# Third attention of a four-layer model: low parts of the scores on GpSimd, four score buffers, and gates projected before queries and keys

## The chip, the core and the metric

The kernel runs on one core of a Trainium2 chip. The metric is the time of one execution on the device in microseconds (us). The engines are named TensorE (PE, and PEld for its weight loads), VectorE (DVE), ScalarE (ACT), GpSimd (POOL) and SyncE (SP).

## The reference, cut to what matters

The model has four layers, each an attention and a feed-forward part with a layer norm between stages. The change touches the third attention only, a gated linear attention over 8 sequences of 256 tokens, with 4 heads of 32 query and key channels and 64 value channels. In the reference it runs on chunks with a carried state; written as one product over the whole sequence, as the kernel computes it, it is:

```python
q, k, v, gate = x @ Wq, x @ Wk, x @ Wv, silu(x @ Wg)
g  = log_sigmoid(x @ Wgk + bgk) / 16          # one decay gate per token and head
G  = cumsum(g)                                # along the tokens
A  = (q @ k.T) * DK ** -0.5 * where(t >= s, exp(G[t] - G[s]), 0)
o  = rmsnorm(A @ v) * gnorm_w * gate
x  = layernorm(x + o @ Wo)
```

## The kernel before, in words

Every fp32 matrix product is made of three fp16 ones: a number is split into a high part (its fp16 rounding) and a low part (the rest, in fp16), and `products` (lines 933 to 938) adds high by high, high by low and low by high. So each tensor that goes into a product is read twice from PSUM: once by ScalarE, which writes the high part, and once by VectorE, which subtracts it.

The stage `l2_attn` has three blocks. Each engine has its own program in a block, in the order in which it is written, and engines meet only by semaphores (`wait_ge`). PSUM has 8 banks of 512 fp32 columns.

The first block, the set-up (lines 1294 to 1396): GpSimd clears `q_hi` and `q_lo`, where each head's channels stand among zeros (1296, 1297). TensorE projects queries and keys for four quarters of 512 tokens into banks 0 to 3 and 4 to 7, counting `qk_up`; then, once all four quarters are drained (`pe.wait_ge(qk_lo, NQ)`), sixteen tiles of 128 tokens of values with the decay gate's four columns, and of output gates, two banks a tile, counting `v_up`. ScalarE copies the high parts (1341 and 1342, then 1346) and applies Silu to the gates (1347). VectorE starts by scaling and splitting the output weights (1358, 928, 930), subtracts for the low parts of queries and keys (1366, 1367), adds the gate's bias (1371) and subtracts for the values (1372). When all tiles are through come the decay gates: minus the absolute value (1374), Exp and Ln on ScalarE (1349, 1351), the rest of the log-sigmoid and its split on VectorE (1381, 1383, 928, 930), their running sums on TensorE, as rows (1321) and as columns (1329), and the split of the rows into three bf16 parts (1354, 1389 to 1393) and the sign of the columns (1396).

The second block is the loop over 32 pairs (sequence, head), written by `pipeline` (899): eight steps by themselves, three turns of a hardware loop with eight steps each, and the last pairs' rest. In step k:
- TensorE makes the decay logits of pair k (1417, 1418, 1420), its scores (936 to 938), and the products of pair k-3's decayed scores with the values (936 to 938).
- ScalarE makes the decay `d` by Exp (1453), and the high part of pair k-1's decayed scores, `at_hi` (1458).
- VectorE multiplies scores by decay into `at` (1474) for pair k-1, and subtracts `at_hi` for the low part `at_lo` of pair k-2 (1478). `at` has two buffers, `at_hi` and `at_lo` have four.
- Once in four steps (a sequence is complete) ScalarE squares the outputs (1463), and VectorE sums the squares (1484) and multiplies the outputs by the gate (1486).

GpSimd has no part in this block. The third block normalises and projects the outputs, and a layer norm (lines 65 to 180) and the third mixture of experts follow.

## Time and profile before

| what | value |
|---|---|
| median of 3 runs | 1926.45 us (1925.19 to 1927.71) |
| the profiled execution's own time | 1922.14 us |
| its span, first to last instruction | 1920.2 us |
| busy TensorE, VectorE, ScalarE, GpSimd | 1695.8, 1502.7, 1266.0, 446.6 us |
| mean granted TensorE clock | 0.946 |
| third attention, set-up | 832.1 to 877.2 us |
| third attention, loop | 877.2 to 932.7 us |
| third attention, projection of the outputs | 933 to 949 us |

The page gives the busy time of each engine over the whole span and in 40 slices of 48 us. The third attention fills slices 18 and 19 (of 1 to 40) and a part of the 20th. In a timeline an instruction has its start, its duration and, in brackets, how long its engine had been idle ahead of it and what ended this. Durations of neighbours on one engine can overlap, since an instruction's last part runs beside the next one's first.

### The profile page before, as it was taken

The numbers are of one execution on the slowest core, as the hardware profiler recorded it, in microseconds if no ns is written. First come the engines' busy times: TensorE is split into PE (matmuls) and PEld (weight loads), VectorE is DVE, ScalarE is ACT, GpSimd is POOL, SyncE is SP. The second block draws the span as 40 slices with busy tenths as digits, with TensorE's granted clock in tenths as the row PEclk, the third lists the DMA queues.
The fourth block names the chain that finished last, engine by engine and source line by source line (L and its number), as shares of the span: only waits on it lengthen the run. The fifth ranks groups of instructions, "written<-read, shape, count | busy, mean of one in ns | idle before, by whom it ended". The sixth has DMA issues, their size and how long they took to land. (4 is left out here: it accounts for less than half of the span.)

```text
span 1920.2 us, 46210 instructions
## 1 busy us (share of the span) xinstructions
PE 1695.8 (88%) x16657; PEld 1061.1 (55%) x16662; DVE 1502.7 (78%) x3636; ACT 1266.0 (66%) x3367; POOL 446.6 (23%) x577
## 2 busy tenths in 40 slices
PE   5999978969879999947679999999969999999786
PEld 4999973437634444436444444444436666566453
DVE  4444457968779999977779999999967877788675
ACT  5666646846646655557558888888856666656675
POOL 1000000318411111110012222222214334435333
PEclk9999988979879999968879999999979999999998
DMA  2200005400034444200056666666610000000000
GB/s 82 89 4 4 4 13 213 171 1 2 2 100 167 167 158 156 100 0 1 1 197 230 234 222 226 230 232 222 226 64 23 14 10 23 23 1 1 1 10 15
DMA packets 52462, 174.76 MB, mean 91 GB/s; under 512 B 7377, under 2 KB 32977, under 8 KB 34897
## 3 DMA queue, kind: packets, MB, share of 16 engines
q1 hardware_dynamic: 51152, 170.69, 24.7%
q8 instruction: 107, 1.75, 0.4%
q10 hardware_dynamic: 1152, 1.90, 0.3%
q14 instruction: 51, 0.41, 0.1%
HBM read 168.05 MB, written 2.95 MB: 89 GB/s over the span
## 5 line engine op out<-in xcount | busy, mean ns | idle before, releaser
L864 DVE TENSOR_TENSOR ps<-ps,m_comb 128x512 f32<-128x512 f32 x520 | 363.4, 699 | 22.5 <-DMA m_comb<-m_shares 7.0
L849 DVE TENSOR_TENSOR m_hwlo<-ps,m_hwhi 128x512 f16<-128x512 f32 x520 | 354.0, 681 | 0.3
L825 ACT ACTIVATE m_hwhi<-ps 128x512 f16<-128x512 f32 x520 | 308.3, 593 | 20.4 <-DVE ps L864 19.0
L831 ACT ACTIVATE ps<-ps 128x512 f32<-128x512 f32 x388 | 225.8, 582 | 80.0 <-PE ps L781 79.7
L754 POOL CAST m_whi<-m_stage 128x256 f16<-128x256 f32 (+1 forms) x130 | 55.7, 428 | 899.0 <-PE ps L787 632.5
L781 PE MATMUL ps<-x_hi,m_whi 128*128 128x512 f16 x652 | 249.2, 382 | 9.8 <-DVE m_hwlo L849 5.9
L781 PE MATMUL ps<-x_lo,m_whi 128*128 128x512 f16 x652 | 248.9, 382 | 0.0
L781 PE MATMUL ps<-x_hi,m_wlo 128*128 128x512 f16 x652 | 248.8, 382 | 0.0
L463 DVE TENSOR_TENSOR rn_s_lo<-rn_s_full,rn_s_hi 128x32 f16<-128x32 f32 x512 | 98.7, 193 | 132.4 <-ACT rn_s_full L420 132.4
L787 PE MATMUL ps<-m_hwhi,m_whi 128*128 128x512 f16 x520 | 197.4, 380 | 0.3 <-DVE m_hwlo L849 0.2
L787 PE MATMUL ps<-m_hwlo,m_whi 128*128 128x512 f16 x520 | 197.3, 379 | 0.0
L787 PE MATMUL ps<-m_hwhi,m_wlo 128*128 128x512 f16 x520 | 197.3, 379 | 0.0
L365 PE MATMUL ps<-rn_s_hi,rn_weights 128*128 128x8 f16 x4080 | 186.5, 169 | 0.0
L418 ACT ACTIVATE rn_s_hi<-ps 128x32 f16<-128x32 f32 x512 | 101.3, 198 | 88.7 <-PE ps L382 48.6
L365 PEld LDWEIGHTS ps<-rn_s_hi,rn_weights 128*128 128x128 f16 x4080 | 149.0, 105 | 1.1 <-issue 1.1
L382 PE MATMUL ps<-rn_s_lo,rn_weights 128*128 128x8 f16 x2040 | 141.6, 175 | 1.0 <-issue 1.0
L831 ACT ACTIVATE m_h<-ps 128x512 f32<-128x512 f32 x132 | 78.8, 597 | 90.8 <-PE ps L781 90.8
L781 PEld LDWEIGHTS ps<-x_hi,m_whi 128*128 128x128 f16 x652 | 64.1, 98 | 93.1 <-issue 13.7
L781 PEld LDWEIGHTS ps<-x_hi,m_wlo 128*128 128x128 f16 x652 | 64.2, 98 | 78.3 <-issue 2.4
L781 PEld LDWEIGHTS ps<-x_lo,m_whi 128*128 128x128 f16 x652 | 64.1, 98 | 75.1 <-issue 1.6
L382 PEld LDWEIGHTS ps<-rn_s_lo,rn_weights 128*128 128x128 f16 x2040 | 101.6, 110 | 1.2
L420 ACT ACTIVATE rn_s_full<-ps 128x32 f32<-128x32 f32 x512 | 97.8, 191 | 0.0
(460 smaller groups left out, 3977.6 us busy)
## 6 DMA issues: line engine op xcount, KB each, us to landing
m_comb<-m_shares SPq DMA_DIRECT2D x128, 1024.0 KB, 5.1
m_stage<-in_m_w SPq DMA_DIRECT2D x97, 128.0 KB, 4.6
m_stage<-in_m_w SPq DMA_DIRECT2D x33, 192.0 KB, 4.7
kept_lj_w<-in_lj_w SPq DMA_DIRECT2D x6, 1024.0 KB, 5.1
kept_lq_w<-in_lq_w SPq DMA_DIRECT2D x1, 1600.0 KB, 8.6
kept_la_w<-in_la_w SPq DMA_DIRECT2D x1, 1280.0 KB, 5.8
rn_rows<-in_L_attn_rows SPq DMA_DIRECT2D x4, 256.0 KB, 4.6
rn_xs<-rn_xn_hi SPq DMA_DIRECT2D x32, 32.0 KB, 2.0
```

Source lines behind the costliest of these rows:

```text
L365: nc.tensor.matmul(sums[:, c, :], wt[:, n, :], s_hi[:, prev, n * B:(n + 1) * B], start=False, stop=False, skip_group_check=True)
L382: last = nc.tensor.matmul(sums[:, c, :], at_hi[:, n, :], s_lo[:, prev, n * B:(n + 1) * B], start=False, stop=(c == GP - 1), skip_group_che ...
L418: nc.scalar.activation(s_hi[:, t % (2 * K), g * W:(g + 1) * W], slot(g, t), ACT.Tanh)\
L420: nc.scalar.activation(s_full[:, g, t % 2, :], slot(g, t), ACT.Tanh).then_inc(full_done[g], 1)
L463: nc.vector.tensor_tensor(s_lo[:, t % (2 * K), cut], s_full[:, g, t % 2, :], s_hi[:, t % (2 * K), cut], ALU.subtract).then_inc(lo_done[g], 1)
L754: nc.gpsimd.tensor_copy(w_hi[:, s, :], stage[:, s, :]).then_inc(split_hi, 1)
L781: last = nc.tensor.matmul(out, a[:, s, cols], b[:, cut], start=(a is w_hi and b is x_hi), stop=(a is w_lo))
L787: last = nc.tensor.matmul(acc[k % NQ], a[:, k // NQ % UB, COLS - P:COLS], b[:, k % HB, :], start=False, stop=False, skip_group_check=True)
L825: nc.scalar.activation(hw_hi[:, k % HB, :], weighted(k), ACT.Copy).then_inc(hi_done, 1)
L831: nc.scalar.activation(acted(k), ps[:, 4, :] if gated else bank(k), func).then_inc(act_done, 1)
L849: nc.vector.tensor_tensor(hw_lo[:, k % HB, :], weighted(k), hw_hi[:, k % HB, :], ALU.subtract)\
L864: nc.vector.tensor_tensor(weighted(k), bank(k), comb[:, s, n * QW:(n + 1) * QW], ALU.mult)\
```

## The change

In the set-up, TensorE, ScalarE and VectorE take the sixteen tiles of values and gates first, and the four quarters of queries and keys after them, each into banks as they come free. The decay gates' arithmetic stands on ScalarE and VectorE between the first quarter and the other three. One table set that holds both Exp and Ln is loaded by hand ahead of the Exp. The factor 1/16 goes into the two VectorE instructions around the logarithm, which saves a third. In the loop, GpSimd makes the low part `at_lo` of the decayed scores in place of VectorE, and `at` has four buffers in place of two.

```diff
--- before.py
+++ after.py
@@ -1299,20 +1299,21 @@
 
             @block.tensor
             def _(pe):
-                for n in range(NQ):
-                    x = [t[:, n * QW:(n + 1) * QW] for t in (S.x_hi, S.x_lo)]
-                    products(nc, ps[:, n, :], W_Q, x)
-                    products(nc, ps[:, 4 + n, :], W_K, x).then_inc(qk_up, 1)
                 for i in range(NT):
                     x = [t[:, i * P:(i + 1) * P] for t in (S.x_hi, S.x_lo)]
                     a = 2 * (i % 4)
-                    if i < 4:
-                        pe.wait_ge(qk_lo, NQ)
-                    else:
+                    if i >= 4:
                         pe.wait_ge(v_done, i - 3)
                     products(nc, ps[:, a, 0:HV + H], x, W_V)
                     products(nc, ps[:, a + 1, 0:HV], x, W_G).then_inc(v_up, 1)
-                pe.wait_ge(log_s, 6)
+                for n in range(NQ):
+                    x = [t[:, n * QW:(n + 1) * QW] for t in (S.x_hi, S.x_lo)]
+                    pe.wait_ge(v_done, NT - 3 + n // 2)
+                    products(nc, ps[:, n, :], W_Q, x)
+                    pe.wait_ge(v_done, NT - 1 + n // 2)
+                    products(nc, ps[:, 4 + n, :], W_K, x).then_inc(qk_up, 1)
+                pe.wait_ge(qk_lo, 3)
+                pe.wait_ge(log_s, 5)
 
                 g2 = g_hi, g_lo
                 for a, right in enumerate((tri[:, 0:T], tri[:, T:T + P])):
@@ -1332,23 +1333,28 @@
 
             @block.scalar
             def _(act):
-                act.wait_ge(zero_s, 2)
-                for n in range(NQ):
+                def parts(n):
                     cut = slice(n * QW, (n + 1) * QW)
                     act.wait_ge(qk_up, n + 1)
                     for h in range(H):
                         r = slice(h * DK, (h + 1) * DK)
                         nc.scalar.activation(q_hi[r, h, cut], ps[r, n, :], ACT.Copy)
                     nc.scalar.activation(k_hi[:, cut], ps[:, 4 + n, :], ACT.Copy).then_inc(qk_hi, 1)
+
                 for i in range(NT):
                     act.wait_ge(v_up, i + 1)
                     a = 2 * (i % 4)
                     nc.scalar.activation(v_hi[:, i, :], ps[:, a, 0:HV], ACT.Copy)
                     nc.scalar.activation(gate[:, i, :], ps[:, a + 1, 0:HV], ACT.Silu).then_inc(v_high, 1)
+                act.wait_ge(zero_s, 2)
+                parts(0)
                 act.wait_ge(z_s, 1)
+                nc.scalar.preload_act_table_set("natural_log_exp_and_others")
                 nc.scalar.activation(e[:], za[:], ACT.Exp).then_inc(e_s, 1)
                 act.wait_ge(e_s, 1)
                 nc.scalar.activation(lg[:], e[:], ACT.Ln, bias=S.one).then_inc(e_s, 1)
+                for n in range(1, NQ):
+                    parts(n)
                 act.wait_ge(zero_s, 3)
                 act.wait_ge(rows_up, 1)
                 nc.scalar.activation(G_rows[0:96, :], ps[0:96, 2, 0:T], ACT.Copy).then_inc(rows_s, 1)
@@ -1358,13 +1364,14 @@
                 nc.vector.tensor_scalar(wo[:], wo[:], norm_w[:, 0:1], None, ALU.mult).then_inc(log_s, 1)
                 dve.wait_ge(log_s, 1)
                 split_on(dve, log_s, 2, wo_hi[:], wo_lo[:], wo[:])
-                for n in range(NQ):
+                def parts(n):
                     cut = slice(n * QW, (n + 1) * QW)
                     dve.wait_ge(qk_hi, n + 1)
                     for h in range(H):
                         r = slice(h * DK, (h + 1) * DK)
                         nc.vector.tensor_tensor(q_lo[r, h, cut], ps[r, n, :], q_hi[r, h, cut], ALU.subtract)
                     nc.vector.tensor_tensor(k_lo[:, cut], ps[:, 4 + n, :], k_hi[:, cut], ALU.subtract).then_inc(qk_lo, 1)
+
                 for i in range(NT):
                     a = 2 * (i % 4)
                     dve.wait_ge(v_high, i + 1)
@@ -1375,15 +1382,17 @@
                                                op1=ALU.min).then_inc(z_s, 1)
 
                 dve.wait_ge(z_s, 1)
-                nc.vector.tensor_scalar(z[:], z[:], 0.0, None, ALU.min).then_inc(z_s, 1)
+                nc.vector.tensor_scalar(z[:], z[:], 0.0, 1.0 / 16, ALU.min, ALU.mult).then_inc(z_s, 1)
+                parts(0)
                 dve.wait_ge(z_s, 2)
                 dve.wait_ge(e_s, 2)
-                nc.vector.tensor_tensor(z[:], z[:], lg[:], ALU.subtract).then_inc(log_s, 1)
+                nc.vector.scalar_tensor_tensor(out=z[:], in0=lg[:], scalar=-1.0 / 16, in1=z[:], op0=ALU.mult,
+                                               op1=ALU.add).then_inc(log_s, 1)
                 dve.wait_ge(log_s, 3)
-                nc.vector.tensor_scalar(z[:], z[:], 1.0 / 16, None, ALU.mult).then_inc(log_s, 1)
-                dve.wait_ge(log_s, 4)
                 by_row = [t[:].rearrange("p a (b h) -> p b a h", b=B) for t in (g_hi, g_lo)]
-                split_on(dve, log_s, 5, by_row[0], by_row[1], z[:].rearrange("p (b a) h -> p b a h", b=B)).then_inc(log_s, 1)
+                split_on(dve, log_s, 4, by_row[0], by_row[1], z[:].rearrange("p (b a) h -> p b a h", b=B)).then_inc(log_s, 1)
+                for n in range(1, NQ):
+                    parts(n)
                 dve.wait_ge(rows_s, 1)
                 two, third = slice(0, 64), slice(0, 32)
                 nc.vector.tensor_tensor(G_rest[two, :], ps[two, 2, 0:T], G_rows[two, :], ALU.subtract).then_inc(rows_s, 1)
@@ -1400,7 +1409,7 @@
             *(f"lh_{n}" for n in ("gs_up", "sc_up", "exp", "at", "hi", "lo", "o_up", "sq", "og")))
         U = 2 * H
         with (nc.sbuf_tensor("lh_d", [P, 2, PAIRS], F32) as d,
-              nc.sbuf_tensor("lh_at", [P, 2, PAIRS], F32) as at,
+              nc.sbuf_tensor("lh_at", [P, 4, PAIRS], F32) as at,
               nc.sbuf_tensor("lh_athi", [P, 4, PAIRS], F16) as at_hi,
               nc.sbuf_tensor("lh_atlo", [P, 4, PAIRS], F16) as at_lo,
               nc.Block(no_gpsimd_drain=True) as block):
@@ -1455,13 +1464,22 @@
                     if live(j, k - 1, B * H):
                         wait(act, at_s, j, k, U)
                         wait(act, o_up, j, k - 4, U)
-                        nc.scalar.activation(at_hi[:, (k - 1) % 4, :], at[:, (k - 1) % 2, :], ACT.Copy).then_inc(hi_s, 1)
+                        nc.scalar.activation(at_hi[:, (k - 1) % 4, :], at[:, (k - 1) % 4, :], ACT.Copy).then_inc(hi_s, 1)
                     if k % H == 3 and live(j, k - 4, B * H):
                         b = (k - 4) // H
                         wait(act, o_up, j, H * (b + 1), U)
                         wait(act, og_s, j, b - 1, 2)
                         nc.scalar.activation(sq[:, b % 2, :], ps[:, 4 + b % 2, :], ACT.Square).then_inc(sq_s, 1)
                 pipeline(act, B * H, 4, step, U)
+
+            @block.gpsimd
+            def _(pool):
+                def step(j, k):
+                    if live(j, k, B * H):
+                        wait(pool, hi_s, j, k + 1, U)
+                        nc.gpsimd.tensor_tensor(at_lo[:, k % 4, :], at[:, k % 4, :], at_hi[:, k % 4, :],
+                                                ALU.subtract).then_inc(lo_s, 1)
+                pipeline(pool, B * H, 0, step, U)
 
             @block.vector
             def _(dve):
@@ -1470,13 +1488,9 @@
                         c = (k - 1) % 2
                         wait(dve, exp_s, j, k, U)
                         wait(dve, sc_up, j, k, U)
-                        wait(dve, lo_s, j, k - 2, U)
-                        nc.vector.scalar_tensor_tensor(out=at[:, c, :], in0=ps[:, 2 + c, 0:PAIRS], scalar=DK ** -0.5,
+                        wait(dve, lo_s, j, k - 4, U)
+                        nc.vector.scalar_tensor_tensor(out=at[:, (k - 1) % 4, :], in0=ps[:, 2 + c, 0:PAIRS], scalar=DK ** -0.5,
                                                        in1=d[:, c, :], op0=ALU.mult, op1=ALU.mult).then_inc(at_s, 1)
-                    if live(j, k - 2, B * H):
-                        wait(dve, hi_s, j, k - 1, U)
-                        nc.vector.tensor_tensor(at_lo[:, (k - 2) % 4, :], at[:, k % 2, :], at_hi[:, (k - 2) % 4, :],
-                                                ALU.subtract).then_inc(lo_s, 1)
                     if k % H == 3 and live(j, k - 4, B * H):
                         b = (k - 4) // H
                         wait(dve, sq_s, j, b + 1, 2)
```

## Rows read from the trace of the kernel before

**Rows 1.** Timeline, VectorE, ScalarE, TensorE in the set-up: start us, us, engine, line, names, [idle before].
```profile
832.11 7.07 DVE L1358 TENSOR_SCALAR kept_lg_wo<-kept_lg_wo,kept_lg_norm 128x256 f32<-128x256 f32 x1 [0.96 <-PEq L51]
...
839.54 0.42 DVE L930 TENSOR_TENSOR lg_wolo<-kept_lg_wo,lg_wohi 128x256 f16<-128x256 f32 x1
...
839.07 2.39 ACT L1341 ACTIVATE lg_qhi<-ps 32x512 f16<-32x512 f32 x4 [9.40 <-POOL lg_qlo L1297]
...
850.10 0.60 ACT L1342 ACTIVATE lg_khi<-ps 128x512 f16<-128x512 f32 x1
...
842.10 2.79 DVE L1366 TENSOR_TENSOR lg_qlo<-ps,lg_qhi 32x512 f16<-32x512 f32 x4 [2.13 <-ACT lg_khi L1342]
...
855.10 0.69 DVE L1367 TENSOR_TENSOR lg_klo<-ps,lg_khi 128x512 f16<-128x512 f32 x1
...
855.85 0.40 PE L936 MATMUL ps<-kept_lg_hi,x_hi 128*128 128x260 f16 x1 [15.99 <-DVE lg_klo L1367]
```

**Rows 2.** Timeline of the value and gate tiles, and of VectorE behind the last one.
```profile
857.11 0.42 PE L936 MATMUL ps<-kept_lg_hi,x_hi 128*128 128x260 f16 x1
...
862.28 0.27 PE L936 MATMUL ps<-kept_lg_hi,x_hi 128*128 128x260 f16 x1
...
868.78 0.27 PE L938 MATMUL ps<-kept_lg_hi,x_lo 128*128 128x256 f16 x1
...
869.86 0.41 DVE L1372 TENSOR_TENSOR lg_vlo<-ps,lg_vhi 128x256 f16<-128x256 f32 x1
```

**Rows 3.** Timeline of the gate chain and the loop's first product.
```profile
869.77 1.28 ACT L1349 ACT_TABLE_LOAD   x1
...
871.34 1.28 ACT L1351 ACT_TABLE_LOAD   x1
...
872.63 0.35 ACT L1351 ACTIVATE lg_l<-lg_e,epsilons 128x64 f32<-128x64 f32 x1
...
875.44 0.42 DVE L1389 TENSOR_TENSOR lg_Grest<-ps,lg_Grows 64x256 f32<-64x256 f32 x1 [1.40 <-ACT lg_Grows L1354]
...
877.19 0.37 PE L1417 MATMUL ps<-lg_Grows,kept_lg_pick 128*128 128x256 bf16 x1 [2.00 <-PEq L1287]
```

**Rows 4.** Timeline of one period of the loop.
```profile
893.79 0.60 ACT L1463 ACTIVATE lg_sq<-ps 128x512 f32<-128x512 f32 x1
...
894.57 0.69 DVE L1484 TENSOR_REDUCE lg_ms<-lg_sq 128x512 f32 x1 [0.86 <-ACT lg_sq L1463]
...
895.77 0.55 DVE L1474 SCALAR_TENSOR_TENSOR lh_at<-ps,lh_d 128x384 f32<-128x384 f32 x1
...
896.47 0.28 PE L936 MATMUL ps<-lg_qhi,lg_khi 128*128 x1 [0.85 <-DVE lh_at L1474]
...
898.76 0.28 PE L1417 MATMUL ps<-lg_Grows,kept_lg_pick 128*128 128x256 bf16 x1
...
900.38 0.60 ACT L1463 ACTIVATE lg_sq<-ps 128x512 f32<-128x512 f32 x1
```

**Rows 5.** Windows: stretch, its us, busy us (instructions) of PE, PEld, DVE, ACT, POOL, clock, DMA.
```profile
843.00:844.00 1.00, 0.00 (x0) 0.00 (x0) 0.99 (x2) 0.98 (x3) 0.00 (x0) 0.92 0.00 0
...
860.00:861.00 1.00, 1.00 (x7) 0.71 (x6) 0.87 (x4) 0.59 (x2) 0.00 (x0) 0.55 0.00 0
```

**Rows 6.** Groups of the loop by line: busy us, mean ns, idle before.
```profile
L1478 DVE TENSOR_TENSOR lh_atlo<-lh_at,lh_athi 128x384 f16<-128x384 f32 x32 | 17.6, 549 | 0.1
```

**Rows 7.** Waits of the loop: who waited for whom, us in total, times, longest.
```profile
ACT lh_athi L1458 <- DVE lh_at L1474: 9.3, 7, 1.9
```

**Rows 8.** Timeline of GpSimd and VectorE in the second mixture of experts.
```profile
604.49 0.91 POOL L756 TENSOR_TENSOR m_wlo<-m_stage,m_whi 128x384 f16<-128x384 f32 x1
...
604.51 0.70 DVE L864 TENSOR_TENSOR ps<-ps,m_comb 128x512 f32<-128x512 f32 x1
```

**Rows 9.** Timeline of the loop: a copy of the high part, and its low part's use.
```profile
902.99 0.52 ACT L1458 ACTIVATE lh_athi<-lh_at 128x384 f16<-128x384 f32 x1 [1.06 <-DVE lh_at L1474]
...
904.85 0.19 PE L936 MATMUL ps<-lg_vhi,lh_athi 128*128 x1
```

## The prediction

> **What bounds the kernel now.** The page says TensorE 88%, VectorE 78%, ScalarE 66% busy, but these are averages over the whole model. The diff touches one stage, the third attention, which runs from 832 to 950 us, so I read the timeline of that stretch engine by engine, and after it the waits of the loop. It falls into two blocks: a set-up from 832.1 to 877.2 us, and a loop over 32 (sequence, head) pairs from 877.2 to 932.7 us.
>
> In the set-up, three things line up one behind the other. First, GpSimd's two big memsets hold the stage up: VectorE's first instruction, a 128x256 multiplication, starts with them and shows 7.07 us, and ScalarE starts its first query copy at 839.07, when the second memset is over [rows 1]. Second, the query and key quarters are drained: ScalarE needs 839.07 to 850.70 for four quarters, 2.9 us each (2.39 of query copies and 0.5 of key); VectorE needs 842.10 to 855.79, 3.42 us each. TensorE sits idle for 15.99 us, as it may start on the value tiles only when the last quarter is drained [rows 1]. Third come sixteen value and gate tiles, then the decay gates, and the loop starts at 877.19 [rows 2, 3]. No work but the drain itself fills the TensorE hole, and the gate chain has nothing beside it.
>
> In the loop one period is four heads. Squares start at 893.79 and at 900.38 [rows 4], 6.59 us apart; there are eight squares, and the periods between the first seven are like this one, 6.4 to 6.6 us each. The chain inside one period: square 893.79, VectorE's reduction at 894.57 after 0.86 us of idling for it, the gated output behind it, the next scores at 895.77, TensorE's next score product at 896.47, which had waited for them, then two further steps of TensorE (the last decay of the period at 898.76), and the next square at 900.38 [rows 4].
>
> **The change, part by part.**
> *Order of the set-up.* The first four tiles need no free bank, so TensorE starts them at 832.1, under the memsets. Cold, a tile takes 855.85 to 857.11, 1.26 us [rows 1, 2], so four are through by 837.2. The fifth waits for VectorE's first tile, and VectorE is held by the memsets as before, until 839.96 (0.42 us from 839.54) [rows 1]. Its tile work is a small addition and a 0.41 us subtraction [rows 2], so bank 0 is free at about 840.5. From there twelve tiles remain. Warm, ten tiles took from 862.28 to 868.9, 0.66 us each [rows 2]. Is TensorE warm? The granted clock is 0.92 on the mean in 843 to 844 [rows 5], so it was the higher level until 4 us after the last quarter's products; the engine has an idle gap of only 3.3 us now, but was busy for less at the higher level before it. I take it cold, and 4.6 us until it rises again: after 855.85 the clock was 0.55 on the mean from 860 to 861, so it rose 5.0 us behind the first tile's start [rows 5]. 4.6 us are 3.7 tiles, the other 8.3 take 5.5 us: the last tile ends at 840.5 + 4.6 + 5.5 = 850.6. If it stays warm: 840.5 + 12 x 0.66 = 848.4.
>
> The quarters follow at once, since their banks come free in the meantime (VectorE ended the last tile 1.2 us behind its last product [rows 2], and the first quarter's key product starts 0.66 us behind it, so at worst 0.6 us are waited for, on the last bank only, by a later quarter). Six products of 512 columns are twice the columns of a tile: 1.3 us. So the first quarter is there at 851.9. From there the critical chain is: ScalarE drains quarter 0 (2.9), loads one table (1.28), takes Exp and Ln (869.77 to 872.98 were 3.21 us with two loads of 1.28 in them [rows 3], so 0.65 without), drains quarter 1 (2.9): 859.6. VectorE then drains quarters 1 to 3, 3 x 3.42 = 10.3: 869.9. Its part for quarter 0 (from 854.8 to 858.2) and the shortened gate arithmetic (about 0.8 us) fit before 859.6, with 0.6 to spare. TensorE's row sums wait for quarter 2 of the drain at 866.5, and the round trip by TensorE and ScalarE was 1.40 us of VectorE's idling [rows 3], so they are ready under quarter 3: that wait is gone. From the first rest of the rows (875.44) to the first product of the loop (877.19) were 1.75 us [rows 3]; these stay. Loop start: 869.9 + 1.75 = 871.65, against 877.19: **5.5 us gained**. Bounds: 7.7 when the clock stays; 3.5 when the clock comes back 3 us later than I take it, or hand-offs that I set at nothing add up.
>
> *Tables.* Before, Exp and Ln each had a load, and the loop's Exp a third. One preload serves all. The first saving is in the sum above; the load at the loop's start lay beside the slow first products, and I count nothing for it.
> By the Trainium skill (ScalarE: Activation LUTs, What ACT_TABLE_LOAD costs) a switch of set costs 1283 ns of load and about 1380 ns of drain. The load agrees; the first one of the gate chain shows no idle time ahead of it, and the second starts 1.57 us behind the first with the Exp in between, so no such drain is to be seen [rows 3]. By the page's price the set-up would gain 4.1 instead of 5.5.
>
> *The low part moves to GpSimd.* VectorE loses 32 subtractions of 549 ns, 17.6 us of busy time, the largest number in the change [rows 6]. Is it on the chain? Go round the period once more. From the square to TensorE's score product no subtraction stands in between: reduction, gated output and scores follow each other. From 896.47 on TensorE's own steps set the pace: 896.47, then 898.76 for the decay two steps on, without a wait in between, 1.1 to 1.2 us a step, and the square stands behind the Exp of that decay. The removed subtractions lay in VectorE's slack there. So the period stays, and I count **nothing** for them inside the loop. The waits of the loop say the same: ScalarE waited for scores seven times, 9.3 us in all, once a period behind the square [rows 7]. The bounds are -0.4 us a period (idle times under 0.15 us aren't printed in the timeline, and there are two to three such hand-offs behind 896.47) and +0.4, below.
>
> What takes over is GpSimd's subtraction. The same form, 128x384 f16 from f32, takes 0.91 us in the second mixture of experts, and VectorE's 128x512 beside it takes 0.70 [rows 8], as its 520 fellows do on the page's mean (699 ns). Four make 3.7 us of the 6.5. Its tightest place: copy at 902.99, ends 903.51, plus 0.15 of hand-off, 0.91, and 0.1 to TensorE: 904.67, and TensorE takes that low part at 904.85 [rows 9]. It fits by 0.2 us. Four buffers of full scores are what lets VectorE run on meanwhile; before, each scores instruction waited for the subtraction just ahead of it.
>
> *Ends of the loop.* The last subtraction has no cover: 0.91 + 0.1 for 0.55, 0.4 us lost. The first seven steps, which VectorE's pair of instructions paced, gain some 0.2 us. Net **0.2 us lost**.
>
> Sum: 1922.14 (the profiled execution, whose span is 1920.20) - 5.5 + 0.2 = 1916.8. The median of the runs is 1926.45, 0.22% above the profiled one, so I put the difference of 5.3 on it: **1921.1**.
>
> **Rivals.**
> *R1, the loop gains too.* If the 1.1 to 1.2 us of TensorE's steps after 896.47 are partly waits for VectorE that the trace puts down to nothing, freeing VectorE takes 0.4 us or so off each of seven periods: 3 us more, 1918, and 1915.5 with the warm clock. For it: the score products wait for the scores 0.8 us in every period, and VectorE is the busiest engine here. Against: none of the steps after it shows a wait.
> *R2, GpSimd's hand-offs are late.* The 0.2 us are an estimate on a hand-off of 0.15. If it costs 0.6 in all, each of seven periods loses 0.4, 2.8 us: 1924, no measurable change. For it: four reads and writes per step go by one more engine. Against: ScalarE's and VectorE's hand-offs here take 0.03 to 0.2 us, as from the square's end (894.39) to the reduction (894.57) [rows 4].
> *R3, slower than before: GpSimd and VectorE shut each other out.* The 7.07 us multiplication beside the memsets [rows 1] shows that an instruction of one can wait for the other's. If every GpSimd subtraction excludes VectorE's instructions, a period needs 4 x 0.91 + 4 x 0.56 + 0.69 + 0.68 = 7.25 at least, and with the chain's other parts some 8: 1.5 x 7 = 10 us lost against 5.3 gained, 1931. It decides from 0.8 us a period on; over 0.2% slower from 1.3 on. Against it: [rows 8], where a GpSimd subtraction with two inputs runs beside a VectorE one with one SBUF input, and neither is longer.
> By the Trainium skill (GPSIMD Engine Reference, 3.1 Elementwise) a two-input operation takes 1.96 times VectorE's time; that would be an estimated 1.08 us for 0.55, where the row has 0.91. By it the 0.2 us to spare would be gone and R2 would be likelier, without reaching R3.
> *R4, the set-up doesn't gain.* The new order puts the gate chain, with its load, in the middle of the drains. If the drains slow when TensorE runs beside them, or the clock stays low throughout (twelve tiles at 1.26 and the quarters at twice their time: 6 us more), nothing is left: 1926.
>
> **How the numbers follow.** Forecast (the set-up gains 4 to 7, the loop nothing): 0.55, 1919 to 1923. R1 0.17, R2 0.15, R4 0.07, R3 0.06. No change that can be told is within 0.2%, 3.85 us, so from 1922.6 to 1930.3. Faster: 0.46 of the forecast's 0.55, all of R1, and a little of R2, together 0.66. Same: the rest of the forecast, most of R2, R4 and a part of R3, 0.30. Slower: 0.04. The range that leaves out 2 in 10 goes from R1's 1915.5 to R2's far end, 1925.5.
>
> **What would show it.** Right: TensorE starts tiles at 832.1 and has a gap of 3 us before the fifth; TensorE's 16 us hole is gone; the loop starts at 871 to 872; a period still is 6.5 us, with VectorE idle for longer in it; GpSimd's 128x384 subtractions at 0.91; one table load between set-up and loop. R1 would show as a period near 6.1; R2 as TensorE waiting for the low part in the middle of a period; R3 as scores instructions above 0.56 us or GpSimd above 0.91; R4 as a loop start at 876 or later. The forecast is wrong if the last value tile ends later than 853, or if the drains take more than 3.4 us a quarter.

## The result, and the profile after

The changed kernel takes 1920.77 us in the median of 8 runs (1919.05 to 1924.5), the kernel before 1927.15 in 8 runs beside it (1925.19 to 1928.69). The medians are 6.4 us apart. The ratio, rounded, is 0.997, with a 95% interval of 0.996 to 0.998, which is 3.9 to 7.7 us less. The forecast was 1921.1, a gain of 5.3.

The spans of the two profiled executions, 1920.2 and 1920.0 us, don't show this, since this execution reached the third attention 4.6 us later (GpSimd's first memset at 836.63 instead of 832.07). No code differs up to there. So I compare stretches, each from its own start. The page shows one difference ahead of the stage: the granted clock is at 7, 5, 5, 5, 5 tenths in the first five slices of the changed kernel's profile, where the one before has 9s.

```profile
span 1920.0 us, 46245 instructions
...
PEclk7555568979869999978779999999979999999998
```

The same line of the kernel before:

```profile
PEclk9999988979879999968879999999979999999998
```

This isn't where the 4.6 us come from. ScalarE's work is 1.9 us late at 72 us and still 1.9 us late at 250 us, so the low slices from 96 to 240 us added nothing. Two of the runs below, with the output weights split late and with the gate arithmetic last, have 9s in these slices, and their first memsets come at 836.22 and 837.96; the run with both edits has the low digits, and its first memset comes at 833.70. What makes an execution arrive early or late isn't known.

| stretch, from events in the timelines | before | after |
|---|---|---|
| set-up: first memset to the loop's first product | 45.1 | 39.5 |
| loop: first product to the end of the last gated output | 55.5 | 55.3 |
| of it, first product to first square | 10.2 | 9.6 |
| of it, seven periods between squares | 6.37, 6.59, 6.48, 6.53, 6.50, 6.52, 4.40 | 6.45, 6.59, 6.48, 6.50, 6.48, 6.50, 4.78 |
| third block, from there to the end of its last sum | 16.6 | 18.4 |

(The seventh number is from the last but one to the last square, the emptying of the pipeline.)

The set-up of the changed kernel, in the timeline; by engine, the same columns as [rows 1 to 3]:

```profile
836.67 7.07 DVE L1364 TENSOR_SCALAR kept_lg_wo<-kept_lg_wo,kept_lg_norm 128x256 f32<-128x256 f32 x1 [0.95 <-PEq L51]
...
844.99 0.38 PE L936 MATMUL ps<-kept_lg_hi,x_hi 128*128 128x260 f16 x1 [3.11 <-DVE lg_vlo L1379]
...
854.49 0.27 PE L938 MATMUL ps<-kept_lg_hi,x_lo 128*128 128x256 f16 x1
...
856.30 2.38 ACT L1341 ACTIVATE lg_qhi<-ps 32x512 f16<-32x512 f32 x4 [0.84 <-PE ps L938]
...
859.32 1.28 ACT L1352 ACT_TABLE_LOAD   x1
...
860.90 0.35 ACT L1355 ACTIVATE lg_l<-lg_e,epsilons 128x64 f32<-128x64 f32 x1
...
863.53 0.60 ACT L1342 ACTIVATE lg_khi<-ps 128x512 f16<-128x512 f32 x1
...
864.16 2.79 DVE L1372 TENSOR_TENSOR lg_qlo<-ps,lg_qhi 32x512 f16<-32x512 f32 x4 [0.72 <-ACT lg_khi L1342]
...
874.37 0.41 DVE L1398 TENSOR_TENSOR lg_Grest<-ps,lg_Grows 64x256 f32<-64x256 f32 x1
...
871.11 0.40 PE L1322 MATMUL ps<-kept_lg_tri,lg_ghi 128*32 128x256 f16 x3 [11.03 <-DVE lg_klo L1373]
...
876.11 0.37 PE L1426 MATMUL ps<-lg_Grows,kept_lg_pick 128*128 128x256 bf16 x1 [3.90 <-PEq L1287]
```

VectorE's first instruction is held for 7.07 us as before. The fifth tile starts 8.3 us behind the stage's first products, with 3.1 us of idling in front, and the last tile's last product at 854.49. ScalarE drains the first quarter from 856.30, then come one load (859.32), Exp and Ln, and the second quarter is drained at 864.13. VectorE's three last quarters run from 864.16 on without a gap, and the rest of the rows follows at 874.37 with no idle time in front, where [rows 3] had 1.40 us. The hole of 15.99 us of [rows 1] is gone; TensorE's idle time now is its wait for the third quarter's low part (871.11), which nobody waits for.

One period of the loop, as in [rows 4], and GpSimd's part:

```profile
892.18 0.60 ACT L1472 ACTIVATE lg_sq<-ps 128x512 f32<-128x512 f32 x1
...
892.96 0.69 DVE L1498 TENSOR_REDUCE lg_ms<-lg_sq 128x512 f32 x1 [1.59 <-ACT lg_sq L1472]
...
894.16 1.01 DVE L1492 SCALAR_TENSOR_TENSOR lh_at<-ps,lh_d 128x384 f32<-128x384 f32 x2
...
894.85 0.28 PE L936 MATMUL ps<-lg_qhi,lg_khi 128*128 x1 [0.85 <-DVE lh_at L1492]
...
897.16 0.28 PE L1426 MATMUL ps<-lg_Grows,kept_lg_pick 128*128 128x256 bf16 x1
...
898.77 0.59 ACT L1472 ACTIVATE lg_sq<-ps 128x512 f32<-128x512 f32 x1
...
888.89 1.95 POOL L1480 TENSOR_TENSOR lh_atlo<-lh_at,lh_athi 128x384 f16<-128x384 f32 x2 [2.00 <-ACT lh_athi L1467]
```

Square 892.18, the sum 0.78 us behind its start, the scores 1.20 behind that, TensorE's score product 0.69 later, the decay two steps on 2.31 later, the next square at 898.77. In [rows 4] the same distances are 0.78, 1.20, 0.70, 2.29, and the period is 6.59 in both. What has changed is that the sum had waited 0.86 us for the square and now waits 1.59: VectorE has less to do and idles for longer. GpSimd starts 0.08 us behind the end of the copy (888.29 + 0.52).

The groups and the waits of the loop:

```profile
L1480 POOL TENSOR_TENSOR lh_atlo<-lh_at,lh_athi 128x384 f16<-128x384 f32 x32 | 29.2, 913 | 55.6 <-ACT lh_athi L1467 54.3
```

```profile
DVE lg_ms L1498 <- ACT lg_sq L1472: 13.9, 8, 2.9
...
ACT lh_athi L1467 <- DVE lh_at L1492: 9.4, 7, 1.9
...
DVE lh_at L1492 <- POOL lh_atlo L1480: 0.8, 1, 0.8
...
PE ps L936 <- POOL lh_atlo L1480: 3.5, 3, 2.5
```

GpSimd's 32 subtractions take 913 ns each, for the 549 ns of [rows 6]. ScalarE still waits 9.4 us, seven times, for scores ([rows 7]: 9.3). VectorE's waits for the square grew to 13.9 us. TensorE's three waits for GpSimd's low part, 3.5 us in all, are among the last pairs, at 924.71, 925.88 and 928.81, and none is in the middle of the loop.

### The profile page after: what moved, and what is told of

It is laid out like the page before. It is cut to its first block and busy times, and to the rows that moved or that the text cites. A ratio compares the mean times of both kernels' runs of the same rounds, so it can differ in the third digit from the quotient of the medians.

```text
span 1920.0 us, 46245 instructions
## 1 busy us (share of the span) xinstructions
PE 1698.5 (88%) x16657; PEld 1063.1 (55%) x16662; DVE 1486.6 (77%) x3603; ACT 1262.2 (66%) x3365; POOL 474.9 (25%) x609
## 5 line engine op out<-in xcount | busy, mean ns | idle before, releaser
L781 PE MATMUL ps<-x_hi,m_whi 128*128 128x512 f16 x652 | 249.5, 383 | 10.2 <-DVE m_hwlo L849 6.3
```

Of the source, the lines that this page charges most:

```text
L781: last = nc.tensor.matmul(out, a[:, s, cols], b[:, cut], start=(a is w_hi and b is x_hi), stop=(a is w_lo))
```

## The experiments

All stretches below are taken from the timelines in the same way as in the table. Each kernel was timed beside the kernel before, which had medians of 1927.3 to 1928.1.

The theory: the whole gain is the set-up's, by its order and its one table load; in the loop the chain square, sum, gated output, scores, score product, two steps of TensorE sets the period, and the low part is on neither side of it. The rival: freeing VectorE of 17.6 us of busy time brings a part of it.

### The two halves, each alone

**The changed set-up with the old loop.** The edit takes the loop's block from the kernel before:

```diff
-              nc.sbuf_tensor("lh_at", [P, 4, PAIRS], F32) as at,
+              nc.sbuf_tensor("lh_at", [P, 2, PAIRS], F32) as at,
...
-            @block.gpsimd
...
+                    if live(j, k - 2, B * H):
+                        wait(dve, hi_s, j, k - 1, U)
+                        nc.vector.tensor_tensor(at_lo[:, (k - 2) % 4, :], at[:, k % 2, :], ...
```

> The changed set-up (values and gates first, one table set, 1/16 folded in) with the old loop: VectorE takes the low part, two buffers of full scores. If the whole gain is the set-up's: set-up 39.4 us instead of 45.1, period of the loop still 6.50, whole loop 55.5, and 5 to 6.5 us below the kernel before, that is within 1.5 us of the full change (1920.8). If moving the low part to GpSimd brings a part of the 6.4 us that were measured (rival R1 in a weaker form), this one gives up that part: 1922.5 or more.

Measured: 1922.19 us (6 runs), ratio 0.9967 (0.9955 to 0.9979). Set-up 39.5, loop 55.4, first square after 10.1, periods of 6.36 to 6.60.

**The old set-up with the changed loop.** The other way round.

> The old set-up with the changed loop: GpSimd takes the low part, four buffers. If the low part on VectorE was in slack: period 6.50, the first seven steps 0.2 to 0.6 us shorter, the last pair 0.4 us longer, and the time within 1 us of the kernel before (1926 to 1928). If freeing VectorE of 17.6 us of busy time helps: 2 us or more below it, period under 6.3.

Measured: 1927.68 us (11 runs), ratio 0.9997 (0.9988 to 1.0006). Set-up 45.2, loop 55.6, first square after 10.0, periods of 6.40 to 6.57, the last one 4.78 instead of 4.40.

What follows: the set-up alone has the whole gain within the intervals, and the loop's edit alone can't be told from no change. 1922.19 lies close to the 1922.5 that I had set for the rival, and the median by itself would not settle it; the second run does, with its interval of -2.3 to +1.2 us, and so does the equality of the periods. The 0.38 us at the end of the loop are the price of GpSimd's slower subtraction where nothing covers it.

### Is there room on GpSimd, and what do four buffers bring?

**The subtraction issued twice**, the first one into a spare tensor:

```diff
                         wait(pool, hi_s, j, k + 1, U)
+                        nc.gpsimd.tensor_tensor(spare[:, k % 4, :], at[:, k % 4, :], at_hi[:, k % 4, :],
+                                                ALU.subtract)
                         nc.gpsimd.tensor_tensor(at_lo[:, k % 4, :], at[:, k % 4, :], at_hi[:, k % 4, :],
```

> The changed kernel with each GpSimd subtraction issued twice (the first one into a spare tensor of four buffers), so that GpSimd needs about 1.85 us a pair, 7.4 us a period of four pairs. If GpSimd's part is hidden by its 2.8 us of idling a period until it fills the period of 6.5: the loop becomes GpSimd's, period 7.3 to 7.5 (7 x 0.9 = 6 us) plus 0.9 at the end: 1927 to 1929. If GpSimd were already on the chain of each pair, every pair would cost the whole 0.91: 32 x 0.91 = 29 us, 1950. If its work didn't matter at all: 1921.7.

Measured: 1930.63 us (10 runs), ratio 1.0016 (1.0007 to 1.0025). GpSimd's timeline in the loop and its place among the waits:

```profile
895.41 0.91 POOL L1481 TENSOR_TENSOR lh_spare<-lh_at,lh_athi 128x384 f16<-128x384 f32 x1
...
896.28 0.91 POOL L1483 TENSOR_TENSOR lh_atlo<-lh_at,lh_athi 128x384 f16<-128x384 f32 x1
...
897.15 0.91 POOL L1481 TENSOR_TENSOR lh_spare<-lh_at,lh_athi 128x384 f16<-128x384 f32 x1
...
PE ps L936 <- POOL lh_atlo L1483: 11.5, 23, 1.6
```

GpSimd starts one instruction every 0.87 us. The period is 7.26 to 7.46 us. The loop is 63.8 us long, 8.5 more: 2.7 up to the first square, 0.8 on each of six periods, 0.9 in the last one. The steady period came out as expected, though not from 1.85 us a pair: eight starts take 7.0 us, and once a period GpSimd waits 0.3 us more for a copy. The start I had left out, where GpSimd with two instructions (1.74 us) is slower than the others' 1.03 us a pair and has no stall to catch up in. Its 2.7 us are more than the 1.6 us by which the time lies above the upper end. 32 added instructions of 0.91 us cost 8.5 us, not 29: most of the work is hidden until GpSimd's period is full.

**Two buffers of full scores in place of four**, the rest as in the changed kernel:

```diff
-              nc.sbuf_tensor("lh_at", [P, 4, PAIRS], F32) as at,
+              nc.sbuf_tensor("lh_at", [P, 2, PAIRS], F32) as at,
...
-                        wait(dve, lo_s, j, k - 4, U)
+                        wait(dve, lo_s, j, k - 2, U)
```

> The changed kernel with two buffers of full scores instead of four, so that VectorE's scores of pair k wait for GpSimd's subtraction of pair k-2. A scores instruction, the copy and the subtraction follow each other for each buffer: 0.56 + 0.52 + 0.15 + 0.91 + 0.1 and about 0.3 of ScalarE's queue, 2.5 us for two pairs, 1.27 a pair against the 1.1 to 1.2 us of TensorE's steps. Theory: the period grows by 0.2 to 0.5, 1.5 to 3.5 us in all, 1922.5 to 1924.5. If the buffers don't matter: 1920.8, period 6.50. If each pair is made to wait for a whole GpSimd instruction: over 1930.

Measured: 1920.96 us (4 runs), ratio 0.9959 (0.9943 to 0.9974); periods of 6.37 to 6.61, loop 55.6. The waits of its loop:

```profile
DVE lh_at L1492 <- POOL lh_atlo L1480: 12.2, 15, 1.3
...
ACT lh_athi L1467 <- DVE lh_at L1492: 9.3, 7, 1.9
```

My 0.2 to 0.5 us a period were wrong. VectorE does wait for GpSimd, 15 times and 12.2 us in all, but ScalarE's wait for scores is 9.3 us as before, so none of this reaches the chain. In one period the timelines show where it is lost: two of the four scores start 0.4 and 0.2 us later than in the changed kernel, and the copies behind them start at the same place within 0.04 us, as ScalarE does the next pair's Exps ahead of the copy in both. In this order of the work the four buffers bring at most the 0.3 us between the two loops.

### The pieces of the set-up

**No table set loaded by hand:**

```diff
                 act.wait_ge(z_s, 1)
-                nc.scalar.preload_act_table_set("natural_log_exp_and_others")
```

> The changed kernel without the load of the combined table set by hand; Exp and Ln then get one load each, and the loop's Exp a third, as before. The chain of the set-up runs through Ln, so it should lengthen by one load, 1.28 us: set-up 40.7 instead of 39.5; the loop's start has its load beside TensorE's slow first products, 0 to 0.5 us. In all 1.3 to 1.8 us above the changed kernel, 1922 to 1923. By the Trainium skill (ScalarE: Activation LUTs, What ACT_TABLE_LOAD costs), with a drain of about 1.38 us at each switch, an estimated 2.7 us.

Measured: 1923.91 us (11 runs), ratio 0.998 (0.9971 to 0.9989). Set-up 40.8, first square after 10.5 instead of 9.6. ScalarE's timeline:

```profile
856.03 1.28 ACT L1352 ACT_TABLE_LOAD   x1
...
857.33 0.26 ACT L1352 ACTIVATE lg_e<-lg_abs 128x64 f32<-128x64 f32 x1
...
857.60 1.28 ACT L1354 ACT_TABLE_LOAD   x1
...
874.07 1.28 ACT L1461 ACT_TABLE_LOAD   x1 [3.64 <-PEq L1287]
...
875.36 0.73 ACT L1461 ACTIVATE lh_d<-ps,lg_G 128x256 f32<-128x256 f32 x2
...
876.33 0.73 ACT L1461 ACTIVATE lh_d<-ps,lg_G 128x256 f32<-128x256 f32 x2 [0.24 <-PE ps L1428]
```

The same two pairs of Exps in the changed kernel, whose loop starts at 876.11 (here at 874.11):

```profile
876.84 0.73 ACT L1462 ACTIVATE lh_d<-ps,lg_G 128x256 f32<-128x256 f32 x2 [4.42 <-PE ps L1429]
...
878.34 0.73 ACT L1462 ACTIVATE lh_d<-ps,lg_G 128x256 f32<-128x256 f32 x2 [0.76 <-PE ps L1429]
```

The second load starts 0.01 us behind the Exp (857.33 + 0.26) and adds 1.28 us to the chain; set-up 1.29 longer. The loop starts with its own load, and the first square comes 0.9 later, more than the 0.5 that I had allowed. But this isn't the load. The first Exp of the loop starts 1.25 us behind the loop's first product, against 0.73 in the changed kernel, and the second pair's Exp at 2.22 in both, so the 0.5 us are gone one pair later. What differs from there on is the clock. In seven kernels whose loops are the same up to the first square, the square follows the moment at which TensorE's clock rises, both in us behind the loop's first product:

| kernel | clock rises at | first square at |
|---|---|---|
| changed kernel | 3.1 | 9.6 |
| sums later | 3.2 | 9.7 |
| loop alone | 4.3 | 10.0 |
| both edits | 4.5 | 10.1 |
| weights late | 4.7 | 10.2 |
| this one | 5.3 | 10.5 |
| gate arithmetic last | 5.8 | 10.7 |

Only the loop alone and this one have a load at the loop's start, and they stand in one row with the others; the last one has its table loaded by hand and is later still. So the one table set is worth 1.3 us on the gate chain, and nothing at the loop's start that these runs can tell. By the Trainium skill (ScalarE: Activation LUTs, What ACT_TABLE_LOAD costs) a switch costs another 1380 ns of drain; here the measurement decides, and the set-up's 1.29 has no room for it.

**The gate arithmetic behind all four quarters** instead of behind the first:

```diff
                 parts(0)
+                for n in range(1, NQ):
+                    parts(n)
                 act.wait_ge(z_s, 1)
...
-                for n in range(1, NQ):
-                    parts(n)
```

(and the same on VectorE)

> The changed kernel with the decay gates' arithmetic behind all four quarters, on ScalarE and VectorE, instead of between the first quarter and the other three; values still come first. VectorE then drains the quarters without a gap from 2.9 us behind the first quarter's products (13.7 us), and the gate arithmetic (0.7), the round trip by TensorE and ScalarE (1.4) and the 1.75 us to the loop follow: 20.5 us instead of 19.7, so set-up 40.2 to 40.4 instead of 39.5 and 0.7 to 1 us above the changed kernel. If the place of the gate arithmetic is what brought most of the gain: 3 us or more above.

Measured: 1922.18 us (8 runs), ratio 0.9973 (0.9962 to 0.9983), set-up 40.2. The place of the gate arithmetic is worth 0.8 us of set-up. The median is 1.4 us above the changed kernel's, more than the 0.7 to 1 expected; the first square comes 1.1 us later in this profile, with the clock. Of the 5.6 us of set-up, 0.8 go to the place and 1.3 to the table; about 3.5 are left for taking the values first, beside the memsets, and for folding in the 1/16, if the parts add up. Neither was tried by itself.

**The output weights scaled and split behind the tiles:**

```diff
             def _(dve):
-                nc.vector.tensor_scalar(wo[:], wo[:], norm_w[:, 0:1], None, ALU.mult).then_inc(log_s, 1)
-                dve.wait_ge(log_s, 1)
-                split_on(dve, log_s, 2, wo_hi[:], wo_lo[:], wo[:])
...
                 nc.vector.tensor_scalar(z[:], z[:], 0.0, 1.0 / 16, ALU.min, ALU.mult).then_inc(z_s, 1)
+                nc.vector.tensor_scalar(wo[:], wo[:], norm_w[:, 0:1], None, ALU.mult).then_inc(log_s, 1)
+                dve.wait_ge(log_s, 1)
+                split_on(dve, log_s, 2, wo_hi[:], wo_lo[:], wo[:])
```

> The changed kernel with VectorE's scaling and splitting of the output weights moved behind the tiles, into its idle 2.9 us before the first quarter's subtraction. Theory: only that first VectorE instruction is shut out by GpSimd's memsets (7.07 us); the tiles' own VectorE work, with one input from PSUM, is not. Then the fifth tile starts right behind the fourth, TensorE stays at the higher clock, and the last tile ends some 5 us earlier: set-up 34.5 instead of 39.5, 1915 to 1916.5. Rival: every VectorE instruction is held until the memsets end at 7.0 us; then the fifth tile starts at most 0.9 us earlier and the time is 1920 to 1921.

Measured: 1915.09 us (5 runs), ratio 0.9931 (0.9917 to 0.9944), set-up 34.6. VectorE's timeline and ScalarE's first drain; here the first memset starts at 836.22, and the second one ends 7.0 us later:

```profile
839.92 0.41 DVE L1376 TENSOR_TENSOR lg_vlo<-ps,lg_vhi 128x256 f16<-128x256 f32 x1
...
851.08 0.35 DVE L1383 TENSOR_SCALAR kept_lg_wo<-kept_lg_wo,kept_lg_norm 128x256 f32<-128x256 f32 x1
...
851.00 2.39 ACT L1341 ACTIVATE lg_qhi<-ps 32x512 f16<-32x512 f32 x4 [0.84 <-PE ps L938]
```

VectorE's low parts start at 839.92 and take their usual 0.41 us while GpSimd's second memset runs; the multiplication of the weights takes 0.35 us at 851.08, where it showed 7.07 beside the memsets. ScalarE starts on the first quarter 14.8 us behind the first memset, against 19.7 in the changed kernel. In the changed kernel the granted clock is 0.52 on the mean from 845 to 846, behind the gap, and it rises again at 848.5; here it is 1.00 in that stretch and stays up until 858.4. So the 3.1 us gap in front of the fifth tile, and with it the loss of the higher clock, was the price of one small VectorE instruction at the head of its queue. (The edit moves three; the other two take 0.3 and 0.4 us.) By the Trainium skill (SBUF — State Buffer, Who interferes with whom) a VectorE instruction that can enter a 2-port mode, tensor_scalar among them, and a GpSimd instruction shut each other out for their whole length, and one with at most one SBUF input outside these modes doesn't; this trace agrees, with 7.07 and 0.35 us for the one and 0.41 for the other.

### The chain in the loop

**VectorE's sum and gated output one step later:**

```diff
-                    if k % H == 3 and live(j, k - 4, B * H):
-                        b = (k - 4) // H
+                    if k % H == 0 and live(j, k - 5, B * H):
+                        b = (k - 5) // H
                         wait(dve, sq_s, j, b + 1, 2)
...
-                pipeline(dve, B * H, 4, step, U)
+                pipeline(dve, B * H, 5, step, U)
```

> The changed kernel with VectorE's sum of squares and gated output issued one step later, behind the scores of the next pair, so that ScalarE's square, the sum and the gated output no longer stand between two scores. If that chain sets the period of 6.50, as the prediction says, the next bounds are TensorE's own steps (four of 1.1 to 1.35 us) and ScalarE's 4.6 us: period 5.0 to 5.3, seven times 1.2 to 1.5, 1910 to 1912.5. If TensorE's steps or GpSimd (3.7 us) set the period already: no change, 1920.8.

Measured: 1911.29 us (4 runs), ratio 0.9914 (0.9899 to 0.993). Periods of 5.31 to 5.74, 5.48 in the mean, and 2.53 for the last; loop 47.0 instead of 55.3. Three squares, and VectorE behind the second:

```profile
889.09 0.60 ACT L1472 ACTIVATE lg_sq<-ps 128x512 f32<-128x512 f32 x1
...
894.50 0.60 ACT L1472 ACTIVATE lg_sq<-ps 128x512 f32<-128x512 f32 x1
...
900.24 0.60 ACT L1472 ACTIVATE lg_sq<-ps 128x512 f32<-128x512 f32 x1
...
895.24 0.69 DVE L1498 TENSOR_REDUCE lg_ms<-lg_sq 128x512 f32 x1 [0.37 <-ACT lg_sq L1472]
...
896.44 0.55 DVE L1492 SCALAR_TENSOR_TENSOR lh_at<-ps,lh_d 128x384 f32<-128x384 f32 x1
```

The next scores' copy no longer stands behind the square: in the waits of this loop ScalarE's wait for scores is 0.2 us, once, where it was 9.4 us. This shows that the square's chain set the period, which up to here was only read from a timeline. The period is a little above the 5.0 to 5.3 that I expected; TensorE shows 0.5 us or less of idle time in each of the two periods above, so its own steps are the likely next bound, which no run tests.

**The same with the low part on VectorE** (the changed set-up, the old loop, the sums later):

> The changed set-up, the old loop with the low part on VectorE, and the sums one step later. If the low part was hidden only because the square chain was longer, VectorE is next: four pairs of instructions at 1.155 us and 1.20 us of sums, period 5.8 to 5.9, 0.65 x 7 = 4.5 us below the changed kernel: 1916 to 1917.5, and about 4 to 5 us above the same with GpSimd. If the low part on VectorE costs nothing in this order either, this one is as fast as with GpSimd.

Measured: 1915.28 us (4 runs), ratio 0.9932 (0.9915 to 0.9948). Periods of 5.33 to 5.78, 5.57 in the mean, 3.29 for the last; loop 48.7. VectorE:

```profile
891.41 0.55 DVE L1487 TENSOR_TENSOR lh_atlo<-lh_at,lh_athi 128x384 f16<-128x384 f32 x1
...
891.87 0.68 DVE L1493 TENSOR_REDUCE lg_ms<-lg_sq 128x512 f32 x1
...
892.47 0.68 DVE L1495 TENSOR_TENSOR lg_og<-ps,lg_gate 128x512 f32 x1
...
893.07 0.55 DVE L1483 SCALAR_TENSOR_TENSOR lh_at<-ps,lh_d 128x384 f32<-128x384 f32 x1
...
897.37 0.68 DVE L1493 TENSOR_REDUCE lg_ms<-lg_sq 128x512 f32 x1
```

VectorE shows no idle time from sum to sum, 5.50 us: it is full. I had expected 5.8 to 5.9 and had added the wait between subtraction and scores four times, but the sums stand between the last pair, so it comes three times. The loop is 1.6 us longer than with GpSimd: 0.4 before the first square, where the clocks hardly differ, 0.5 in six periods and 0.8 in the last one. The medians differ by 4.0, with 1.3 us more in the third block of this profile, and the two intervals overlap. So the move to GpSimd pays something in this order, 1.6 us by the traces, and little of it in the steady periods; the rest isn't settled.

**Both edits together:**

> The changed kernel with both edits that helped alone: the output weights scaled and split behind the tiles, and VectorE's sums one step later in the loop. They lie in different blocks, so they should add up: set-up 34.6, loop 47.0, and 5.5 + 9.5 = 15 us below the changed kernel, 1905 to 1907. If the third block falls on the other side of a clock step (16.6 or 18.3 us so far), 1.7 us either way.

Measured: 1906.89 us (4 runs), ratio 0.9898 (0.9883 to 0.9913): 20 us below the kernel before and 14 below the changed one. Set-up 34.5, loop 47.4, third block 17.9. Against the changed kernel that is 5.0 and 7.9 us, where the two edits alone gave 4.9 and 8.3: they add up, nearly.

## Why the prediction was right or wrong

**The set-up** came out close to the sum, but for the moment at which the clock rose. Counted back by the 4.56 us by which this execution is late, the fifth tile starts at 840.4 (forecast 840.5), the last tile ends at 850.2 (850.6), the first drain starts at 851.7 (851.9), the second quarter is drained at 859.6 (859.6), the rest of the rows starts at 869.8 (869.9), the loop at 871.55 (871.65). The clock was low again behind the gap, as chosen, and rose 3.5 us later rather than 4.6, which is the 0.4 us at the last tile. The gain is 5.6 where the sum has 5.5.

**The table** was priced at 1.28 us on the gate chain; the run without the load by hand shows 1.29. That the load at the loop's start counts for nothing holds too, by the Exps: it delays the first one by 0.5 us and the second pair's by nothing. The 0.9 us by which the first square is later without the load by hand go with the clock, as the table there shows.

**The low part** inside the loop was counted at nothing, and the old set-up with the new loop gives 0.9997. The reason given, that the subtractions lay in VectorE's slack and the square's chain sets the period, is shown from the other side by moving the sums: period 5.48 in place of 6.50.

**GpSimd's 0.91 us** and its place with 0.2 us to spare held: the periods don't differ. The estimated 0.15 us of hand-off was 0.08. Twice the work filled the period: 7.0 us of eight starts and 0.3 of waiting.

**The ends of the loop** were a loss of 0.4 and a gain of 0.2. The loss is 0.38 in every kernel with GpSimd's part once, four buffers and the sums in their place; with two buffers it is 0.17, for a reason that stays open. The gain is 0.2 in the loop-only kernel, whose clock rose where it did before (4.3 and 4.2 us behind the first product), and 0.6 in the changed one, where it rose at 3.1. So 0.4 of the 0.6 is the clock's, which the sum didn't have.

**What failed in the sum** is a term it didn't have: the third block, whose code is untouched, took 18.35 us instead of 16.64. With it the profiled executions give 5.6 + 0.2 - 1.7 = 4.1 us, at the lower end of the interval of the timed runs (3.9 to 7.7); their medians are 6.4 apart. So the forecast's 5.3 lies about halfway between the two. Whether the timed executions have this loss as the profiled one has isn't known; nothing measures it in them. That 1921.1 is only 0.3 us from the measured median is luck in part: the gain was 1.1 us larger than forecast, and the 1926.45 that it was taken from, a median of three, was 0.7 below the 1927.15 of the eight runs.

**The rivals.** R1 (the loop gains too) falls with the loop-only run. R2 and R3 (GpSimd's hand-offs, mutual exclusion) fall with the unchanged periods, R2 also with TensorE's waits for the low part, all of them at the loop's end, and R3 with VectorE's 553 ns for the scores (556 before) beside GpSimd's 913; R3's mechanism exists, but at another place, the weights' multiplication. R4 falls with 39.5.

## What to carry to other kernels

The busiest engine of a loop isn't its bound: go round one period by the waits, and see which chain closes. Here 17.6 us of VectorE's work could be moved away for nothing, while moving two instructions by one step, with no work taken off, gave 8 us of the loop; only then did the first move begin to pay. And look at what stands at the head of each queue: one small instruction beside another engine's memset held a whole stage up for 3 us, and its clock with it, 4.9 us in all.

## What the runs showed of the hardware

The third block's time differs from profile to profile while its code is the same, and it goes with TensorE's clock. TensorE's granted clock in the changed kernel and, below, in the kernel before (windows: stretch, us, busy us of PE, PEld, DVE, ACT, POOL, clock, DMA):

```profile
939.00:940.00 1.00, 0.05 (x1) 0.08 (x2) 0.81 (x1) 0.96 (x1) 0.00 (x0) 0.50 0.00 0
...
944.00:945.00 1.00, 1.00 (x6) 0.39 (x4) 0.52 (x2) 0.66 (x1) 0.00 (x0) 0.98 0.00 0
```

```profile
939.00:940.00 1.00, 0.93 (x7) 0.69 (x5) 1.00 (x2) 0.68 (x2) 0.00 (x0) 0.79 0.00 0
```

Before, the clock rose to the higher of its two levels (2.4 GHz) in 939 to 940, 3 us behind the block's first products at 936.6; in the changed kernel it was still at the lower level there and rose at 944, 8.7 us behind its first ones at 935.3. Over all profiles the block took either 18.3 to 18.4 us (the changed kernel, its set-up alone, two buffers, low part on VectorE with later sums) and 17.9 (both edits), or 16.6 to 17.0 (the kernel before and the other six runs). The clock rose 7.9 to 8.7 us behind the block's first products in the five long ones, and 2.8 to 3.6 us in the seven short ones. So a gain of 5 us ahead of it can come out 1.7 larger or smaller by a block that nobody touched. What decides between the two was not tried.

The second: VectorE instructions with one operand in PSUM and one in SBUF keep their time beside GpSimd, the subtraction at 128x256 (0.41 us) beside a memset and the scores at 128x384 (0.55 us) beside the subtractions, while a 128x256 multiplication by a column, all in SBUF, took 7.07 us beside the memsets and 0.35 without them.
